# The passage to layer 0 and the transposes of h1 in a two-layer graph kernel

## What was changed

Four things are done together. The last group's four supports are no longer made in the first stage: TensorE makes one of them after each odd chunk of tile 0's scores, and ScalarE and VectorE split it there; h of that group gets a third buffer for this. The masks of tile 1's chunks 0 to 3, their copies for the transposes and the stores of two of the transposed chunks come between the steps of tile 0's second half, and tile 1's casts of adj are moved to fit. h1 is rectified and split before its transpose into a staging slot of the ring that the probabilities use, transposed by a DMA, and multiplied by weight1 one step later than before. The PSUM bank that TensorE's transposes of h1 used becomes a fourth bank for scores.

```diff
-SCORE_BANKS = 3
+SCORE_BANKS = 4
...
+H1_AFTER = 5
...
+    turns = []
+    for i in range(TILES):
+        for c in range(CHUNKS):
+            turns.append((i, c))
+            if c == H1_AFTER and i >= 2:
+                turns.append((i - 2, "h1"))
+    turns += [(TILES - 2, "h1"), (TILES - 1, "h1")]
+    used, holds, found = {}, {}, {}
+    for n, turn in enumerate(turns):
+        row = turn[0] if turn[1] != "h1" else min(turn[0] + 2, TILES - 1)
+        slots = SLOTS[row // SUPER]
+        slot = min(slots, key=lambda k: (used.get(k, -1), slots.index(k)))
+        found[turn] = (slot, holds.get(slot))
+        used[slot], holds[slot] = n, turn
     return found
...
-        score_ps = [banks[:, b, :] for b in range(SCORE_BANKS)]
+        score_ps = [banks[:, b, :] for b in (0, 1, 2, 6)]
...
-        h1T_ps = banks[:, 6, :]
...
+                    sp.wait_ge(s_done, TILES)
...
+            def transpose_h1(i):
+                sp.wait_ge(h1_lo_made, i + 1)
+                wait_from(sp, y_done, i)
+                sp.dma_start_transpose(h1T[:, :, :, :].rearrange("p h k n -> p (h k) n"),
+                                       stage[stages()[i, "h1"][0]].rearrange("p h n -> p (h n)")).then_inc(h1T_in, 16)
...
                 for c in range(CHUNKS):
                     transpose_probs(i, c)
+                    if c == H1_AFTER and i >= 2:
+                        transpose_h1(i - 2)
+                    if i == 0 and c in (4, 5):
+                        store_scoresT(1, c - 3)
                     if i + 1 < TILES and c in (3, 5, 7):
...
+            transpose_h1(TILES - 2)
...
+            transpose_h1(TILES - 1)
...
+            def stage_free(i, c):
...
+                slot, before = stages()[i, c]
...
+                elif before[1] == "h1":
+                    act.wait_ge(h1T_in, (before[0] + 1) * 16)
+                else:
+                    act.wait_ge(pT_in[before[1]], (before[0] + 1) * 16)
+                return slot
...
+            def h1_hi_of(i):
+                act.wait_ge(h1_made, i + 1)
+                slot = stage_free(i, "h1")
+                nc.scalar.activation(stage[slot][:, 0], h1_sb[:, :], ACT.Relu).then_inc(h1_hi_made, 1)
...
-                for c in range(R + 1, CHUNKS):
+                for c in range(R + 1 if i != 1 else BPC, CHUNKS):
...
+                    if i == 0 and c % 2:
+                        s_hi_of((GROUPS - 1) * GT + c // 2, c // 2)
...
                 exp_part(i, 2)
+                if i == 0:
+                    cast_adj(1, 0)
                 p_hi_of(i, 0)
                 exp_part(i, 3)
+                if i == 0:
+                    cast_adj(1, 1)
                 p_hi_of(i, 1)
+                if 0 < i < TILES - 1:
+                    cast_adj(i + 1, 0)
+                p_hi_of(i, 2)
+                if i == 0:
+                    raw_of(1, 1)
+                p_hi_of(i, 3)
+                if i == 0:
+                    raw_of(1, 2)
+                    copy_scoresT(1, 1)
+                if 0 < i < TILES - 1:
+                    cast_adj(i + 1, 1)
+                p_hi_of(i, 4)
+                if i == 0:
+                    raw_of(1, 3)
+                    copy_scoresT(1, 2)
                 if i >= 3:
                     y_hi_of(i - 3)
-                if i + 1 < TILES:
-                    cast_adj(i + 1, 0)
-                p_hi_of(i, 2)
-                p_hi_of(i, 3)
-                if i + 1 < TILES:
-                    cast_adj(i + 1, 1)
-                p_hi_of(i, 4)
+                p_hi_of(i, 5)
                 if i >= 2:
-                    h1T_hi_of(i - 2)
-                p_hi_of(i, 5)
+                    h1_hi_of(i - 2)
...
+                wait_from(dve, h1_lo_made, i)
...
+            def h1_lo_of(i):
+                dve.wait_ge(h1_hi_made, i + 1)
+                to = stage[stages()[i, "h1"][0]]
+                nc.vector.scalar_tensor_tensor(out=to[:, 1], in0=h1_sb[:, :], scalar=0.0, in1=to[:, 0],
+                                               op0=ALU.max, op1=ALU.subtract).then_inc(h1_lo_made, 1)
...
-                for c in range(min(R, MASKED_EARLY), CHUNKS):
+                for c in range(min(R, MASKED_EARLY) if i != 1 else BPC, CHUNKS):
...
+                    if i == 0 and c % 2:
+                        s_lo_of((GROUPS - 1) * GT + c // 2, c // 2)
...
-                        if c == 3 and i >= 3:
+                        if c == 5 and i >= 3:
                             y_lo_of(i - 3)
-                        if c == 5:
-                            h1T_lo_of(i - 2)
                     if i + 1 < TILES:
-                        if c in (3, 4):
+                        if i and c in (3, 4):
                             make_penalty(i + 1, c - 3)
                         if c == 6 and i + 1 < SEARCHED:
...
                     p_lo_of(i, c)
+                    if c == H1_AFTER and i >= 2:
+                        h1_lo_of(i - 2)
+                    if i == 0 and c < BPC:
+                        if c % 2 == 0:
+                            make_penalty(1, c // 2)
+                        dve.wait_ge(pT_lo_made, c + 1)
+                        mask_scores(1, c)
...
+            def support(j, slot, t):
+                wait_from(pe, s_lo_made, j - 1)
+                rows = slice(t * P, (t + 1) * P)
+                product(s_ps[t % 2], lambda a, k: hT[slot][:, a, k, rows], lambda b, k: w_hl[:, b, k, :], s_done)
...
+            project(GROUPS - 3, 1, 0)
+            project(GROUPS - 2, 0, 1)
+            project(GROUPS - 1, 2, None, supports=False)
...
-            def transpose_h1(i):
-                pe.wait_ge(h1_made, i + 1)
-                wait_from(pe, h1T_lo_made, i)
-                transposed(h1T_ps, lambda k: h1_sb[:, k * P:(k + 1) * P], h1T_done)
...
-                pe.wait_ge(h1T_lo_made, i + 1)
+                pe.wait_ge(h1T_in, (i + 1) * 16)
...
+                    if i == 0:
+                        pe.wait_ge(s_lo_made, TILES)
...
+                    if i == 0 and c == CHUNKS - 1:
+                        pe.wait_ge(g_lo_made, GROUPS * KD)
                     make_scores(i, c)
...
+                    if i == 0 and c % 2:
+                        support((GROUPS - 1) * GT + c // 2, 2, c // 2)
...
-                    if c == 4 and i >= 2:
-                        transpose_h1(i - 2)
-                    if c == 6 and i >= 2:
-                        make_y(i - 2)
-
-            pe.wait_ge(s_lo_made, TILES)
+                    if c == 1 and i >= 3:
+                        make_y(i - 3)
+
+            pe.wait_ge(g_lo_made, (GROUPS - 1) * KD + 2)
...
-                if c == 4:
-                    transpose_h1(TILES - 2)
-                if c == 6:
+                if c == 1:
+                    make_y(TILES - 3)
+                if c == 7:
                     make_y(TILES - 2)
...
-            transpose_h1(TILES - 1)
```

More of the change, by code:

```diff
@@ L195, in build_program @@
         edge_hl = shared[:, 0:4096].rearrange("p (h k n) -> p h k n", h=2, k=KD)
-        w_hl = shared[:, 4096:8192].rearrange("p (h k n) -> p h k n", h=2, k=KD)
         adj_16 = shared[:, 0:2048].bitcast(bf16).rearrange("p (s n) -> p s n", s=2)
@@ L206, in build_program @@
             "p (c h b n) -> p c h b n", c=CHUNKS, h=2, b=BPC)
-        hT = probs[:, :].bitcast(f16).rearrange("p (s h k n) -> p s h k n", s=2, h=2, k=KD)
+        w_hl = arena[:, 4].bitcast(f16).rearrange("p (h k n) -> p h k n", h=2, k=KD)
+        hT = [a.rearrange("p (h k n) -> p h k n", h=2, k=KD)
+              for a in (probs[:, 0:2048].bitcast(f16), probs[:, 2048:4096].bitcast(f16), arena[:, 3].bitcast(f16))]
         xg = arena[:, 0:2].rearrange("p a n -> p (a n)").bitcast(f32).rearrange("p (s t d) -> p s t d", s=2, t=GT)
-        hg = arena[:, 2:4].rearrange("p a n -> p (a n)").bitcast(f32).rearrange("p (s t d) -> p s t d", s=2, t=GT)
+        hg = [arena[:, a].bitcast(f32).rearrange("p (t d) -> p t d", t=GT) for a in (3, 2)]
         stage_edge = s_lo[:, 24:32, :].rearrange("p a b -> p (a b)").bitcast(f32)
@@ L289, in build_program @@
         h1_made = sem("h1_made")
-        h1T_done = sem("h1T_done")
-        h1T_hi_made = sem("h1T_hi_made")
-        h1T_lo_made = sem("h1T_lo_made")
+        h1_hi_made = sem("h1_hi_made")
+        h1_lo_made = sem("h1_lo_made")
+        h1T_in = sem("h1T_in")
         y_done = sem("y_done")
@@ L372, in transpose_probs @@
                 sp.wait_ge(pT_lo_made, n + 1)
+                if n == 0:
+                    sp.wait_ge(s_done, TILES)
                 wait_from(sp, att_done, n - CHUNKS + 1)
                 sp.dma_start_transpose(pT[:, c].rearrange("p h b n -> p (h b) n"),
-                                       stage[stages()[n][0]].rearrange("p h n -> p (h n)")).then_inc(pT_in[c], 16)
+                                       stage[stages()[i, c][0]].rearrange("p h n -> p (h n)")).then_inc(pT_in[c], 16)
+            def transpose_h1(i):
[3 more added lines that the diff above has]
```

(132 more changed lines are left out.)

## What the kernel has to compute

```python
# x: 4096 x 512, adj: 4096 x 4096, all weights 512 wide
# layer 0
h = relu(layernorm(x))
node_att = softmax(h @ node_w, axis=0)
g = h @ edge_w
e = where(adj > 0, g @ g.T, -9e15)
out = adj * (node_att * softmax(e, axis=1)) @ (h @ weight)
x = x + out + bias
# layer 1
h = relu(layernorm(x))
x = x + relu((adj @ h) @ weight1)
```

## Where the time went without the edit

| what | value |
|---|---|
| median of 3 runs (range) | 1867.82 us (1866.21 to 1869.01) |
| the profiled execution's own time | 1872.58 us |
| its span | 1870.7 us |
| TensorE busy | 1817.0 us, 97% |
| VectorE busy | 980.3 us, 52% |
| ScalarE busy | 657.8 us, 35% |
| DMA queue of the kernel, share of 16 engines' span | 67.4% |
| chain of work that ended last: TensorE, VectorE, DMA, ScalarE | 80%, 6%, 6%, 4% |

### Its profile

The page is one execution under the profiler, slowest core; times in us unless marked ns, Lnnn a source line. Parts: engine busy times, 40 slices in busy tenths (PEclk is TensorE's granted clock), DMA queues, the critical chain, the costliest instruction groups (busy, mean ns, idle before and its releaser), DMA issues.

```text
span 1870.7 us, 23669 instructions
## 1 busy us (share of the span) xinstructions
PE 1817.0 (97%) x8710; PEld 867.2 (46%) x8710; DVE 980.3 (52%) x2067; ACT 657.8 (35%) x1062; POOL 67.8 (4%) x80
## 2 busy tenths in 40 slices
PE   6999969999999999999999999999999999999999
PEld 3444434444444444444444444444444444444444
DVE  7765445565656556676677887767761311200000
ACT  3332444444444444544454554544530000000000
POOL 0000000000000000000000000000000000000000
PEclk9999989999999999999999999999999999999999
DMA  5101266666677777888889999999989966744400
GB/s 184 47 28 50 85 156 163 163 172 172 180 182 187 177 200 180 186 204 207 219 200 231 234 228 256 252 243 251 264 181 238 266 188 182 196 113 110 109 17 22
DMA packets 531893, 323.81 MB, mean 173 GB/s; under 512 B 411216, under 2 KB 468560, under 8 KB 521552
## 3 DMA queue, kind: packets, MB, share of 16 engines
q1 hardware_dynamic: 531792, 322.51, 67.4%
HBM read 142.08 MB, written 79.69 MB: 119 GB/s over the span
## 4 chain that ended last, share of the span: by engine, by line
PE 80%; DVE 6%; DMA 6%; ACT 4%; issue 3%; SPq 1%; POOL 0%; DVEq 0%; ACTq 0%; POOLq 0%
PE banks L1018 28%; PE banks L1096 24%; PE banks L1138 24%; PE banks L1024 4%; DMA arena<-shared 2%; ACT probs L569 2%; DMA adj_scratch<-shared 2%; DMA x_sb<-in_x 1%; DVE shared L695 1%; DVE probs L838 1%; ACT shared L599 1%; DVE probs L846 1%; SPq L374 1%; ACT shared L563 1%; DVE shared L820 1%
## 5 line engine op out<-in xcount | busy, mean ns | idle before, releaser
L1096 PE MATMUL banks<-s_hi,arena 128*128 128x512 f16 x2048 | 629.9, 380 | 0.0
L1096 PE MATMUL banks<-s_lo,arena 128*128 128x512 f16 x1024 | 388.9, 380 | 0.0
L1096 PEld LDWEIGHTS banks<-s_hi,arena 128*128 128x128 f16 x2048 | 200.7, 98 | 233.0 <-issue 1.6
L599 ACT ACTIVATE shared<-probs 128x512 f16<-128x512 f32 x237 | 147.4, 626 | 255.3 <-DMA arena<-shared 230.4
L695 DVE SCALAR_TENSOR_TENSOR shared<-probs,shared 128x512 f16<-128x512 f32 x237 | 164.1, 695 | 124.1 <-ACT shared L599 124.1
L1018 PE MATMUL banks<-gT_hi 128*128 128x512 f16 x576 | 219.3, 381 | 1.4 <-DVE s_lo L695 1.4
L1018 PE MATMUL banks<-gT_lo,gT_hi 128*128 128x512 f16 x576 | 219.3, 381 | 0.0
L1018 PE MATMUL banks<-gT_hi,gT_lo 128*128 128x512 f16 x576 | 219.1, 380 | 0.0
L985 DVE TENSOR_TENSOR s_lo<-s_lo,probs 128x512 f32<-128x512 f32 x32 | 22.1, 692 | 367.6 <-ACT s_lo L664 367.6
L838 DVE CUSTOM_DVE_ANT_0 probs<-banks,shared 128x512 f32<-128x512 f32 x144 | 98.8, 691 | 204.1 <-PE banks L1018 202.3
L1138 PE MATMUL banks<-gT_hi,arena 128*128 128x512 f16 x512 | 194.0, 379 | 0.0
(11 more groups left out here) (89 smaller groups left out, 1648.1 us busy)
## 6 DMA issues: line engine op xcount, KB each, us to landing
arena<-in_adj SPq DMA_DIRECT2D x64, 1024.0 KB, 6.2
adj_scratch<-shared SPq DMA_DIRECT2D x128, 256.0 KB, 5.6
scores_scratch<-scoresT_sb SPq DMA_DIRECT2D x112, 256.0 KB, 2.3
probs<-scores_scratch SPq DMA_DIRECT2D x112, 256.0 KB, 3.6
s_lo<-in_adj SPq DMA_DIRECT2D x16, 1024.0 KB, 5.7
arena<-in_x SPq DMA_DIRECT2D x8, 1024.0 KB, 5.4
x_sb<-in_x SPq DMA_DIRECT2D x32, 256.0 KB, 3.9
x_scratch<-x_sb SPq DMA_DIRECT2D x32, 256.0 KB, 5.7
```

What stands on the lines that cost most here:

```text
L599: nc.scalar.activation(stage[slot][:, 0], probs[:, c * CW:(c + 1) * CW], ACT.Copy, scale=P_SCALE).then_inc(pT_hi_made, 1)
L1096: last = nc.tensor.matmul(att_ps[i % 2], pT[:, c, h, b, :], s[:, j, :], start=(j == 0 and m == 0), stop=(j == TILES - 1 and m == 2))
```

## Timing with the edit

New time over old: 1.0077, so slower.

The changed kernel takes 1884.28 us (median of 5 runs, 1881.63 to 1889.07) against 1869.01 us (1866.21 to 1873.82) for the kernel before: a ratio of 1.0077, with a 95% interval of 1.0055 to 1.0099. It is slower, by 0.8%, and the interval lies wholly above 1. The profiled execution has a span of 1883.9 us, 13.2 us more than before.

A forecast was written before the change was run, and what follows sets the result against it. TensorE, busy 97% of the span, was taken to bound the kernel. The terms summed as 1867.8 - 13 (passage) - 14 (h1's transposes) - 7 (idle time) + 6 (DMA queue) = 1840 us, between 1827 and 1856.

The forecast's parts named there:

- TensorE bounds the kernel, so only its idle time and its own work count: Whole kernel: TensorE is busy 97% of the span, so only its idle time and own work set the time.
- A group of h1's four transposes is worth 0.44 us, 14 us in all: h1's transposes leave TensorE: the product after a group started 0.44 us later, so 32 groups give 14 us.
- The idle time of TensorE ahead of h1's transposes and of y's product, 7 us, goes: Idle time ahead of h1's transposes, 5.7 us, and most of the 3.3 us ahead of y's product vanish: 7 us.
- 32 transposes on a full DMA queue cost 6 us, a guess: 32 transposes join a DMA queue at share 0.99 from 1100 to 1300 us; charged 6 us, a guess.
- The passage from tile 0 to tile 1 gives 13 us: Tile 0 to 1: three products with transposes 9 us, slow clock 3 us, late supports 1 us.
- The slow clock after the gap: At the passage, 5.85 us up to 259.69 ran at about half the rate; 3 us counted as won.
- The strongest way to a slower end: each added transpose lengthens the ring's turn, late tiles grow by 4 us each, 1875 us: Late stretch bound by the DMA queue; eight to ten late tiles grow some 4 us each: 1875 us; slower 0.08.

## Looking back

### Why the prediction was wrong

The forecast was 1840 us, faster; the kernel took 1884.28 us for 1869.01 before, slower. The main cause is the h1 part of the change: with h1's transposes and y put back as they were and all else kept the kernel took 1865.04 us, so moving h1's transposes to DMA costs 19 us. The forecast had the same part as a gain of 15 us (14 and 7 less 6), which is 34 of the 44 us between 1840 and 1884.28; another 8 are what the rest of the change fell short (13 us forecast, about 5 measured in that run). The h1 part costs its 19 us in two places. All times of tiles here run from one tile's row maximum to another's. In tiles 11 to 19 h1's turn in the ring of two staging slots lengthens the chain that feeds TensorE (310.0 us for 296.2 before; 293.2 with a slot of its own for h1). In tiles 23 to 31, where the ring has three to six slots, the added DMA transposes themselves cost the time (253.0 us for 241.3; 254.8 with the own slot; 238.9 with h1 not transposed at all, a run of 1841.94 us).

- *TensorE bounds the kernel, so only its idle time and its own work count.* True of the kernel before, not of the changed one. This step failed, since it left out the chain beside it: row maximum, exponentials, eight turns of the staging ring, the next tile's masks. Before, that chain just kept up: between tiles 18 and 19 the raw copy ended at 999.82 us, 1.0 us ahead of the transposes that read it. With about 2.2 us more on the chain and 0.4 us less on TensorE, TensorE waits 1 to 3.6 us in most tiles from 700 to 1270 us (24.9 us of waits for raw copies outside the passage, 3.8 before).
- *A group of h1's four transposes is worth 0.44 us, 14 us in all.* The size was right where TensorE sets the pace: a tile interval of 44.5 us became 44.1. Further on TensorE only waited longer. In the trace of the kernel before, one such float32 transpose has a mean of 274 ns; the Trainium skill, "TensorE: Matmul & The Clock Gate", Part 4 (PE-mode transpose), gives about 275 ns for a 128x128 bf16 one in a kernel. The trace comes out close to that, for another type; four pipelined ones hold up the next product by 0.44 us, not by four times 0.27.
- *The idle time of TensorE ahead of h1's transposes and of y's product, 7 us, goes.* It went, and 12.0 us of waiting for the DMA transpose of h1 came, between 1320 and 1390 us.
- *32 transposes on a full DMA queue cost 6 us, a guess.* This is the other step that failed: the term was mis-sized, and it stood for one mechanism where there are two. The change lost 13.8 us in tiles 11 to 19, 3.8 in 19 to 23 and 11.7 in 23 to 31. The first loss lies where the DMA share is 0.80 to 0.89 and is no matter of load, but of slots: ScalarE stood idle 48.7 us ahead of h1's high parts, 45.0 of them for a slot, and 4.6 us when h1 had its own, with every DMA transpose kept.
- *The passage from tile 0 to tile 1 gives 13 us.* It gave 7.0: the time from tile 0's row maximum to tile 1's fell from 44.9 to 37.9 us. The one wait of TensorE, 16.37 us, became two. That at chunk 4 was foreseen, but it lasts 9.07 us; one of 3.63 us ahead of it was not. Tile 0's own end comes later (the first mask after it moved from 251.85 to 255.12) with the masks, copies and stores that were put between its chunks; which of them delays it no run shows. The slow clock after the gap, said to go, stayed for about 3 us instead of 5.85 (four transposes took 1.09 us there, 0.60 at full clock).
- *The strongest way to a slower end: each added transpose lengthens the ring's turn, late tiles grow by 4 us each, 1875 us.* It was given a chance of 0.08, and its two halves came true in different tiles. In 11 to 19 it was the ring's turn, without a full DMA queue; in 23 to 31 it was the added transposes, without the ring, as a slot of h1's own changed nothing there. These sixteen intervals grew by about 1.6 us on average (13.8 + 11.7 over 16), not ten by 4.

A product of y later in a tile, so that its wait comes later, brought 1861.87 us against 1864.88 with intervals that overlap, and 10.7 us of waits for DMA, all before y's product, became 11.0 us, 5.9 of them before other products. The Trainium skill, "DMA: Bandwidth & Descriptors", Rules for kernel authors, advises to issue a DMA early and wait on it late. In the last tiles of this kernel, at a DMA share of 0.98, the waits for DMA moved and did not shrink.

Open: whether the last eight tiles are held up by the transfers themselves or by h1's place ahead of the last chunks in the queue of SyncE. The traces speak for the place: with h1's transpose between them, chunk 7's is issued 7.2 us after chunk 5's, without it 5.1 us, and 2.1 us a tile is about what the tiles lose. A kernel with h1's transpose behind chunk 7's wasn't run. Open too is why tiles 19 to 23 take 4 to 5 us more than before (129.9 us) in the changed kernel, with h1's own slot and with h1 not transposed alike (133.7, 134.7 and 135.0 us). What they hold is one wait of TensorE for a raw copy of 3.6 to 4.1 us and a slower clock behind it (0.83 to 0.91 as the mean of 20 us). It stands in all three traces with y's product after chunk 1, and with y's product after chunk 4 the wait is 0.64 us and the tiles take 128.7 us; with one trace each, a cause is not shown.

The tile times are of one execution each, and in the late tiles a difference of a few us should not be leaned on: the runs with h1's own slot took 1857.44 to 1869.22 us, those with h1 not transposed 1838.46 to 1850.41, and in both kernels the profiled one was the slowest.

### What to carry to other kernels

Before work is moved off the busiest engine, the chain beside it has to be timed as well: what slack had it in each tile, and does the moved work take a turn in it. A small ring of buffers is such a chain; here a new user of it cost a full turn of 2.2 us per round, though no engine of that chain and no queue was full. A queue that is near its limit in one stage is to be priced from that stage, since a transfer that was free in the first tiles cost 2 us a tile in the last (254.8 - 238.9 over eight).

### What the runs showed of the hardware

The DMA share didn't tell whether a transfer was free. In this kernel, with h1 not transposed the share from 1100 to 1300 us was still 1.04, with TensorE busy 197.27 of 200 us; in the changed kernel it was 1.04 too, with 194.04 us, and with h1 in its own slot 1.02, with 193.03 us. And in tiles 11 to 19, at a share of 0.83 from 600 to 900 us, the transposes of h1 cost nothing in themselves (293.2 us with them in their own slot, 294.0 without), though their turns in the ring did (310.0). What told them apart was only taking the transposes, or the slot, away.
